# A 32-pair causal attention on one core: both projections of the next pair move behind the first score unit, the value projections behind the second, and ScalarE issues a quarter of the block transfers

**Profile.** The page is one execution under the profiler, slowest core; times in us unless marked ns, Lnnn a source line. Parts: engine busy times, 40 slices in busy tenths (PEclk is TensorE's granted clock), DMA queues, the critical chain, the costliest instruction groups (busy, mean ns, idle before and its releaser), DMA issues. The chain is left out here.

```text
span 715.9 us, 11425 instructions
## 1 busy us (share of the span) xinstructions
PE 582.7 (81%) x3520; PEld 323.4 (45%) x3520; DVE 538.9 (75%) x1483; ACT 403.0 (56%) x1001; POOL 222.6 (31%) x245
## 2 busy tenths in 40 slices
PE   3899999999999876677788797587886887976594
PEld 2433434443433444444454474354643444743373
DVE  5779888888887476878768867778678687687544
ACT  2058788788886654356455545556455465456221
POOL 5556785374253220112212121312113121112310
PEclk9569999999999995978679999789997799999697
DMA  8000000000000004455546656555646456566501
GB/s 266 6 1 2 1 1 2 1 1 1 1 0 1 1 1 95 97 125 132 127 113 144 145 126 156 138 137 137 151 115 162 113 136 152 122 154 158 135 26 34
DMA packets 32779, 61.19 MB, mean 85 GB/s; under 512 B 9424, under 2 KB 15824, under 8 KB 32592
## 3 DMA queue, kind: packets, MB, share of 16 engines
q1 hardware_dynamic: 32144, 60.41, 35.0%
q10 hardware_dynamic: 576, 0.07, 0.1%
HBM read 4.87 MB, written 1.05 MB: 8 GB/s over the span
## 5 line engine op out<-in xcount | busy, mean ns | idle before, releaser
L1391 ACT ACTIVATE probs<-ps,neg_max_b 128x128 f32<-128x128 f32 (+3 forms) x256 | 133.4, 530 | 187.0 <-DVE neg_max_b L1114 187.0
L1033 DVE TENSOR_REDUCE neg_max<-ps 128x1 f32<-128x512 f32 x256 | 162.6, 684 | 26.4 <-PE ps L682 23.5
L1327 ACT ACTIVATE probs<-ps 128x512 f32<-128x512 f32 x256 | 141.5, 614 | 34.8 <-PE ps L689 34.5
L1114 DVE CUSTOM_DVE_ANT_0 ps<-ps,causal_mask 128x128 f32<-128x128 f32 (+3 forms) x256 | 118.0, 502 | 21.2 <-PE ps L804 20.9
L1125 DVE STREAM_TRANSPOSE probs<-probs 128x128 f32<-128x128 f32 (+3 forms) x256 | 113.5, 481 | 7.1 <-DMA probs<-probs 6.6
L804 PE MATMUL ps<-stack 64*128 64x128 f32 (+3 forms) x768 | 94.7, 358 | 26.2 <-ACT probs L1391 24.2
L835 PE MATMUL ps<-probs,v_b 128*64 128x256 f32 (+3 forms) x512 | 99.7, 543 | 0.9 <-DMA probs<-probs 0.9
L804 PEld LDWEIGHTS ps<-stack 64*128 64x128 f32 x768 | 60.6, 194 | 59.5 <-issue 36.6
L682 PE MATMUL ps<-stack,q_stack 32*128 32x512 f32 x256 | 79.0, 533 | 10.0 <-DVE neg_max L1033 7.6
L1101 DVE SCALAR_TENSOR_TENSOR stack<-ps,bqkb,stack 128x512 fp32r<-128x512 f32 x64 | 47.9, 749 | 49.1 <-ACT stack L1378 49.1
L689 PE MATMUL ps<-q_stack,stack 32*128 32x512 f32 x256 | 76.9, 506 | 1.2 <-DVE xn_lo L1069 1.2
(11 more groups left out here) (157 smaller groups left out, 945.5 us busy)
## 6 DMA issues: line engine op xcount, KB each, us to landing
probs<-probs SPq DMA_DIRECT2D x512, 104.0 KB, 2.2
v_b<-in_wb SPq DMA_DIRECT2D x1, 1536.0 KB, 7.9
x_res<-in_x SPq DMA_DIRECT2D x4, 256.0 KB, 4.3
out<-x_res SPq DMA_DIRECT2D x4, 256.0 KB, 2.3
bvb<-in_bvb SPq DMA_DIRECT2D x1, 512.0 KB, 6.5
wob<-in_wob SPq DMA_DIRECT2D x1, 512.0 KB, 8.8
probs<-in_wka SPq DMA_DIRECT2D x1, 256.0 KB, 3.8
probs<-in_wqa SPq DMA_DIRECT2D x1, 256.0 KB, 4.0
```

Source lines behind the costliest of these rows:

```text
L1033: dve.tensor_reduce(c.neg_max[:, s % 2, j + a, qt:qt + 1], ps[:, n_bank(("N", s, i, a)), :], AX_X, ALU.max, negate=True).then_inc(c.n_free, 1)
L1114: dve.tensor_tensor_reduce(out=s, in0=s, in1=c.causal_mask[:, S - w:S], scale=-1.0, scalar=FLOAT_MAX, op0=ALU.add, op1=ALU.min, accum_out= ...
L1327: act.activation(probs(j + a, kt), ps[:, t_bank(("T", n, a)), :], ACT.Exp, scale=SCALE_A)\
L1391: act.activation(p_rows(i)[:, a, :], ps[:, 2 * (i % 2) + a, 0:w], ACT.Exp, scale=-1.0, bias=c.neg_max_b[:, h, i:i + 1], accum_out=c.sum_b[ ...
```

**Old kernel.**

- time, median of 3 runs: 716.09 us (715.28 to 721.17)
- the profiled execution: 717.7 us, span 715.9 us
- granted TensorE clock over the span: 0.896
- busy over the span: PE 582.7 us (81%), DVE 538.9 (75%), ACT 403.0 (56%), POOL 222.6 (31%)
- second attention, about 272 to 680 us: DMA engines 58% busy from 385 to 585 us
- probs<-probs DMAs: 512, each 2.2 us from issue to landing

**Task.**

```python
# second attention: 16 heads of 64, causal, ghost term in the denominator
h = layernorm(x)
QKV = h @ Wqkv_w.T + Wqkv_b                    # 128 -> 3 x 16 x 64
Q, K, V = split into heads
scores = einsum('bhqd,bhkd->bhqk', Q, K) / 8 + causal_mask
z = exp(scores - scores.max(-1))
A = einsum('bhqk,bhkd->bhqd', z / (z.sum(-1) + ghost), V)
x = x + A @ Wo_w.T + Wo_b
# mixing layer (twice): r * (relu(xk @ W_k) ** 2 @ W_v), r = sigmoid(xr @ W_r)
```

**Modification.** Nothing that is computed changes. TensorE projects Q and K of the next pair one behind the other after unit 0, K now to bank 5; K waits for bank 5 to be free of values and no longer for the low part of Q. The reciprocals are turned before the product with the values, and both follow unit 1 (the product followed unit 0). The value projections and the output product follow unit 2 (unit 3 before), and wait for the low part of K. VectorE makes both low parts after the maxima of unit 1, and turns the last squares of the pair before ahead of the reciprocals. ScalarE writes both high parts after the exponentials of unit 0, keeps the reciprocals after unit 1 and the output after unit 2. A new function `exchange` issues the DMAs: SyncE issues 12 of a pair and ScalarE 4, two after unit 1 and two after unit 2 of the next step; for the last pair each issues 8.

```diff
+    def exchange(engine, n, g, parts=range(4)):
+        engine.wait_ge(c.squares_ok, UNITS_OF_PAIR * (n + 1))
+        wait(engine, c.ob_ps, n - 1)
+        for h in parts:
+            engine.dma_start(turned(n)[SQ * h:SQ * (h + 1), g, :], squares(n)[SQ * g:SQ * (g + 1), h, :])\
+                  .then_inc(blocks_in(n), 16)
...
@@ project_values_b (TensorE)
                 wait(pe, c.r_sb, n - 2)
                 wait(pe, c.vb_ok, v - 1)
+                pe.wait_ge(c.kb_lo, n + 2)
...
@@ output_product_b (TensorE)
-                    pe.wait_ge(c.vb_ok, values_for(PAIRS * (b + 1) + 3) if b + 1 < B else 2 * TILES * B)
+                    pe.wait_ge(c.vb_ok, values_before(PAIRS * (b + 1) + 3) if b + 1 < B else 2 * TILES * B)
+                    pe.wait_ge(c.kb_lo, pairs_done + 4 if b + 1 < B else ALL)
...
@@ step_b (TensorE)
                 if following:
                     project_b(n + 1, 0, 7, c.qb_ps)
+                    wait(pe, c.vb_ok, values_before(n))
+                    if p == OUT_STEP + 1 and b > 0:
+                        pe.wait_ge(c.b_added, TILES * b)
+                    project_b(n + 1, 1, 5, c.kb_ps)
...
-                if n >= 3:
-                    times_values_b(n - 3)
 
                 scores(n, 1)
...
-                if following:
-                    pe.wait_ge(c.qb_lo, n + 2)
-                    project_b(n + 1, 1, 7, c.kb_ps)
+                if n >= 3:
+                    turn_reciprocals(n - 3)
+                    times_values_b(n - 3)
                 if ahead:
                     pe.wait_ge(c.xn_lo_ok, B + b + 2)
                     project_b(n + 1, 0, 7, c.qb_ps)
-                if n >= 3:
-                    turn_reciprocals(n - 3)
+                    project_b(n + 1, 1, 5, c.kb_ps)
 
                 scores(n, 2)
...
-                if ahead:
-                    pe.wait_ge(c.qb_lo, n + 2)
-                    project_b(n + 1, 1, 7, c.kb_ps)
+                if p in VALUE_STEPS:
+                    for v in (0, 1):
+                        project_values_b(n, values_before(n) + v)
+                if p == OUT_STEP and b > 0:
+                    for t in range(TILES):
+                        output_product_b(b - 1, t, n - 2)
 
                 scores(n, 3)
...
-                if p in VALUE_STEPS:
-                    for v in (0, 1):
-                        project_values_b(n, values_before(n) + v)
-                if p == OUT_STEP and b > 0:
-                    for t in range(TILES):
-                        output_product_b(b - 1, t, n - 2)
...
@@ step_b (VectorE)
                 maxima_b(n, 0)
...
+                if n >= 1:
+                    turn_squares(n - 1, 3)
+                    reciprocals(n - 1)
+
+                maxima_b(n, 1)
                 if following:
                     low(n + 1, 0, c.qb_hi, c.qb_lo)
+                    low(n + 1, 1, c.kb_hi, c.kb_lo, 5)
                 if ahead:
                     input_low_b(b + 1)
-                if n >= 1:
-                    reciprocals(n - 1)
-                    turn_squares(n - 1, 3)
-
-                maxima_b(n, 1)
...
                 maxima_b(n, 2)
-                if following:
-                    low(n + 1, 1, c.kb_hi, c.kb_lo)
+                turn_squares(n, 1)
                 if ahead:
                     low(n + 1, 0, c.qb_hi, c.qb_lo)
-                turn_squares(n, 1)
-
-                if ahead:
-                    low(n + 1, 1, c.kb_hi, c.kb_lo)
+                    low(n + 1, 1, c.kb_hi, c.kb_lo, 5)
+                if p in VALUE_STEPS:
+                    for v in (0, 1):
+                        keep_values_b(values_before(n) + v)
...
                 maxima_b(n, 3)
                 turn_squares(n, 2)
...
-                if p in VALUE_STEPS:
-                    for v in (0, 1):
-                        keep_values_b(values_before(n) + v)
...
@@ step_b (ScalarE)
                 exponentials_b(n, 0)
                 if following:
                     high(n + 1, 0, c.qb_ps, c.qb_hi)
+                    high(n + 1, 1, c.kb_ps, c.kb_hi, 5)
...
                 if n >= 3:
-                    keep_output_b(n - 3)
-                if following:
-                    high(n + 1, 1, c.kb_ps, c.kb_hi)
+                    keep_reciprocals(n - 3)
+                if n >= 1:
+                    exchange(act, n - 1, 3, (0, 1))
...
+                exponentials_b(n, 2)
                 if n >= 3:
-                    keep_reciprocals(n - 3)
-                exponentials_b(n, 2)
-                if ahead:
-                    high(n + 1, 1, c.kb_ps, c.kb_hi)
+                    keep_output_b(n - 3)
+                if n >= 1:
+                    exchange(act, n - 1, 3, (2, 3))
                 exponentials_b(n, 3)
...
@@ after the steps (ScalarE; TensorE likewise turns the reciprocals first)
+            exchange(act, ALL - 1, 2)
+            keep_reciprocals(ALL - 3)
             keep_output_b(ALL - 3)
-            keep_reciprocals(ALL - 3)
+            exchange(act, ALL - 1, 3)
...
@@ SyncE
             for n in range(ALL):
-                sp.wait_ge(c.squares_ok, UNITS_OF_PAIR * (n + 1))
-                wait(sp, c.ob_ps, n - 1)
-                for g in range(QUADS):
-                    for h in range(QUADS):
-                        sp.dma_start(turned(n)[SQ * h:SQ * (h + 1), g, :], squares(n)[SQ * g:SQ * (g + 1), h, :])\
-                          .then_inc(blocks_in(n), 16)
+                for g in range(QUADS - 1 if n + 1 < ALL else QUADS - 2):
+                    exchange(sp, n, g)
```

More of the change, by code:

```diff
@@ L995, in _ @@
                 step_b(n)
+            turn_reciprocals(ALL - 3)
             times_values_b(ALL - 3)
-            turn_reciprocals(ALL - 3)
             pe.wait_ge(c.s_exp, UNITS_OF_PAIR * ALL)
             mix[4].turn_input(pe, 0)
+            turn_reciprocals(ALL - 2)
             times_values_b(ALL - 2)
-            turn_reciprocals(ALL - 2)
             mix[4].keys(pe, 1)
@@ L1006, in _ @@
             mix[4].values(pe, 1)
+            turn_reciprocals(ALL - 1)
             times_values_b(ALL - 1)
-            turn_reciprocals(ALL - 1)
             mix[5].keys(pe, 1)
@@ L1214, in step_b @@
                 maxima_b(n, 2)
-                if following:
-                    low(n + 1, 1, c.kb_hi, c.kb_lo)
+                turn_squares(n, 1)
                 if ahead:
                     low(n + 1, 0, c.qb_hi, c.qb_lo)
-                turn_squares(n, 1)
-                if ahead:
-                    low(n + 1, 1, c.kb_hi, c.kb_lo)
+                    low(n + 1, 1, c.kb_hi, c.kb_lo, 5)
+                if p in VALUE_STEPS:
+                    for v in (0, 1):
+                        keep_values_b(values_before(n) + v)
+                if p == OUT_STEP and b > 0:
+                    for t in range(TILES):
+                        add_output_b(b - 1, t)
                 maxima_b(n, 3)
@@ L1238, in step_b @@
                     mix[3].add(dve)
-                if p == OUT_STEP and b > 0:
-                    for t in range(TILES):
-                        add_output_b(b - 1, t)
             raw_ka, raw_qa, raw_va = raw_weights(c)
@@ L1493, in _ @@
                 step_b(n)
+            exchange(act, ALL - 1, 2)
+            keep_reciprocals(ALL - 3)
             keep_output_b(ALL - 3)
-            keep_reciprocals(ALL - 3)
+            exchange(act, ALL - 1, 3)
             mix[4].keep_input(act, 0)
+            keep_reciprocals(ALL - 2)
             keep_output_b(ALL - 2)
-            keep_reciprocals(ALL - 2)
             mix[4].rectify_and_square(act, 1)
@@ L1502, in _ @@
             mix[5].keep_input(act, 0)
+            keep_reciprocals(ALL - 1)
             keep_output_b(ALL - 1)
-            keep_reciprocals(ALL - 1)
             mix[5].rectify_and_square(act, 1)
```

**After the run.** The edit saved 3.9% of the run time.

The kernel takes 687.8 us (687.04 to 693.3, 4 runs) against 716.44 us before (4 runs): a ratio of 0.961, 95% interval 0.9575 to 0.9644. The profiled execution has a span of 685.2 us against 715.9. Of the four runs of one later kernel, the one with the values last, two took about 704 us at a lower granted clock (0.884 and 0.887 against 0.904), and its time is taken from the other two.

What follows compares the result with a forecast made beforehand. Second-attention steps were taken as bound by the ring where TensorE, VectorE and ScalarE await each other; 0.6 to 1.0 us a step over 28 steps, 17 to 28 us, less value-projection waits, plus the end, gave 694 us, range 677 to 710.

Steps and rivals of the forecast that it cites:

- The wait for the high part goes: Second attention's steps: VectorE's 1.5 us a step waiting for Q or K's high part goes; two thirds expected to survive.
- The queue as the next cap: SyncE's queue: issues take 10.6 us of a 12.75 us step and would soon cap a shorter one; 12 need 8.0 us.
- The value projections as a new cost: Value projections, now ahead of unit 3, bring new waits, taken off the gain; no size given.
- The end, 3 us less: After the last pair, eight issues on each queue instead of sixteen on one may save some 3 us.
- The clock: TensorE's clock, 1.00 then 0.59 over 8.3 us after the low-part wait: fewer stops should bring part back.
- The way to the other side: ScalarE's first two issues wait for the product, delaying exponentials and scores: 0.4 us net a step, 728 us; slower by over 1% 0.07.

**Why the prediction was right, and where it was off.**

The forecast was 694 us, 22 us less, with a range of 677 to 710; the kernel takes 687.8 us, 28.6 us less (ratio 0.961, 0.9575 to 0.9644).

**The main cause.** The kernel is faster because VectorE hardly stands idle any more in the steps with values. In a step with values at full clock VectorE was idle 1.8 us of 11.40 us, above all while it waited for ScalarE's high part of Q or K; after the change it is busy 9.45 us of 9.48 us. The ring of three engines has become a chain bound by one engine. It needs both halves of the change. With only four of a pair's sixteen issues moved to ScalarE the kernel took 712.1 us instead of 716.09 us, and this step stayed at 11.40 us. With everything but the moved issues it took 707.75 us, and VectorE waited 30.7 us for transfers in 260 us. Apart they give 4.0 and 8.3 us. Together they give 31.6 us (684.47 us, with the last pair's transfers all on SyncE, as in the other two): 19 us exist only when both are there, as the second limit, 16 issues of 0.64 us or 10.3 us, lies just under the first of 11.4 us.

**The wait for the high part goes: right, but under-sized.** The prediction took 1.5 us a step for VectorE's wait for ScalarE, expected two thirds to survive, and with a little of the clock wrote 0.6 to 1.0 us; two thirds are 1.0 us already, so the lower part of this range had no working behind it. The steps with values gained mostly 1.6 to 2.0 us; the 31 steps together gained 33.2 us, 1.07 us each, since the output product's step gained 0.3 us and the last step of a batch nothing.

**The queue as the next cap: right.** The prediction said that SyncE's sixteen issues a pair would cap a shorter step soon. With all sixteen left on SyncE the kernel took 707.75 us, with twelve (and the last pair's all on SyncE) 684.47 us. The prediction's 0.66 us an issue came from 251 issues; the trace counts 259 in that stretch, so 0.64 us, and 10.3 us instead of 10.6. The Trainium skill says in "DMA: Bandwidth & Descriptors", section "Issuing engines are not separate DMA queues", that issuing from several engines saves only the sequencer's time, "which is usually small relative to the DMA itself". A single issue agrees with that, 0.64 us beside 2.2 us from issue to landing; sixteen in a row on one queue were 10.3 us and were not small.

**The value projections as a new cost: wrong in sign.** The prediction took off something for new waits of the values, which now stand ahead of unit 3 and wait for the low part of K. From 370 to 560 us no such wait shows. With the values put back behind unit 3 the kernel took 693.2 us instead of 687.8 us, and its steps with values 10.35 to 10.8 us instead of 9.48 us. K now uses one of the values' two banks, so values at the step's end make the next projection of K wait 1.5 us for their eviction. So the move frees the bank in time. The feared wait is real in another order: with the product with the values put back ahead of unit 1, TensorE waited for the low part of K ten times from 385 to 585 us, 1.0 us each.

**The end, 3 us less: wrong in sign.** The prediction expected some 3 us from eight issues on each queue after the last pair instead of sixteen on one. From the last denominators on the end grew by 3.8 us, from 53.54 to 57.37 us. Before, SyncE had issued the last transfer at 675.5 us and the last product started only at 680.9 us, so a faster queue could bring nothing; and ScalarE, which issues eight of them, stood 8.7 us at the first four (2.70 us of issues and the wait ahead of them) before it copied the reciprocals that the ring of the last pairs waits for. With the last sixteen on SyncE the end took 54.1 us; the interval of that kernel's time, 684.47 us, overlaps that of the change, so the price in the time is argued from the trace.

**The clock: right in direction, wrong in place.** The prediction read, in one step, a clock of 1.00 up to TensorE's wait for the low part and 0.59 over the 8.3 us behind it, and expected fewer such stops. That stretch begins in the last step of a batch, where the stop did not go: TensorE stood 1.84 us there before and 2.50 us after, the granted clock stayed at 0.75 and the step gained nothing (13.71 and 13.80 us). Over the middle 200 us the granted clock was 0.91, and 0.94 over the matching 190 us after. It is part of the gain where a batch ends (0.77 before and 0.87 after in one such step, which gained 0.8 us), but the steps at full clock in both kernels gained more, so it isn't the main cause.

**The way to the other side** was ScalarE held back by its issues, at 0.4 us a step. In the steps this did not happen: ScalarE still waited 67.2 us of 190 us for the maxima, so it had the room. At the end it did, for 8.7 us.

**What stays open.** The product with the values behind unit 1 is worth something only in this order: put back ahead of unit 1 the kernel kept most of its gain, 696.61 us (0.9712 against 0.961), and the steps with values in the last three batches took as long in all (119.5 and 119.4 us); moved alone in the old order it made the kernel 10.8% slower. Why the last two steps of a batch take 2.2 and 0.8 us longer with the product ahead was not followed up. Nor was the price of the output product's new place: with it and the values behind unit 3 its step took 13.87 us instead of 14.88 us.

**What to carry to other kernels.**

Compare the busy time of each engine with the length of one step at full clock, not with a stage: 9.6 of 11.4 us said how far the step could fall before VectorE itself was the limit. Then list the limits in order (here 11.4 us for the ring, 10.3 us and its own waits for the issuing queue, 9.5 us for VectorE) and expect a change that lifts only the first to stop at the second. A bank that is shared anew must be free early in the step, so its other user has to move too; and an item in an engine's list that fills a wait should not be moved unless the wait goes with it.

**What the runs showed of the hardware.**

An issue of a small transfer kept SyncE's queue for 0.64 us (259 issues in 166.6 us, waits taken off), and ScalarE likewise: in the last pair it issued four in 2.70 us. That moving the product with the values behind unit 1, and nothing else of the change, could cost 77 us of 718 was a surprise: in a step of 15.88 us TensorE stood 3.1 us in one wait, the granted clock was 0.71 over the step, near the middle of its two levels of 1.2 and 2.4 GHz, and TensorE's busy time for the same work rose from 8.98 to 11.74 us, while those of VectorE and ScalarE changed by less than 0.15 us.
